# Graph network, second layer: six slots for gathered rows, indices copied further ahead, product pairs from the third eight

## The chip, the cores and the metric

The kernel runs on one core of one Trainium2 chip. The metric is the device time of one execution in microseconds (us), taken as the median of several runs. The core has a matrix engine (PE, whose weight loads are shown apart as PEld), a vector engine (DVE), an activation engine (ACT), GpSimd (POOL, which here issues the row gathers) and a queue engine (SP, which issues most DMAs). All hand work to each other with semaphores.

## The reference

Four message-passing layers over a graph of 6250 nodes with 128 features and 106250 edges (self loops included), edges sorted by destination. The second layer is the one that matters:

```python
# h = relu(layernorm(x)), deg = number of edges into each node
h = h @ W
msg = h[src] * (dinv[src] * dinv[dst])[:, None]
agg = segment_sum(msg, dst, num_segments=N)
x = x + relu(agg + b)
```

The kernel scales the rows first (table1 holds the normalized rows times dinv[src]), so that the sum over edges is a plain sum of gathered rows; the product with W and the other dinv follow behind it. Layer 0 is an edge MLP, layer 2 a normalized sum with source and destination exchanged, layer 3 a sum of silu(x[src] + edge attributes).

## The kernel before

Edges are cut into 119 groups of 896 (seven tiles of 128 edges). Because edges are sorted by destination, the destinations of a group lie in a window of 64 nodes whose start is read from a table.

The stage of the second layer does two things for each group c, in bodies that run side by side on the engines:

- **Counting** (for the third layer). DVE makes key masks for group c + 2 (`keyed`, lines 1483 to 1500, 16 instructions), PE multiplies them into a matrix of counts, destinations of the window by source nodes (`build`, line 1872, three passes), ACT copies each pass to `COUNT` (`copy_counts`, line 1032, semaphore `cb_copied`), and SP stores pairs of groups to memory: for groups 1, 5, 9, ... it first transposes by DMA (line 652), waits for it and then stores (line 655), for groups 3, 7, 11, ... it stores directly (line 647). PE also counts degrees (line 1892), which DVE adds up at the start of its body (`add_degrees`, line 1504).
- **Summing the messages.** In most groups by rows: POOL gathers the 896 rows of table1 with seven indirect DMAs (`gather1`, line 864) from indices that DVE copied (`source_indices1`, line 1478); PE multiplies them with a one-hot matrix of the destinations (`aggregate1`, line 1737), and DVE adds the result into the window of the sum (`add_window`, line 1233), then makes the one-hot matrix of a later group (line 1194). In two of every eight groups (2 and 3 of the eight) "by product": PE multiplies the counts of the pair with table1 itself, held in fast memory as three bf16 parts (`product1`, line 1911, 147 matmuls for the pair), with no gather. It runs in the body of group 4 of the eight.

Bodies come in three stretches (`over_eights`, line 464): the first 8 x FIRST_DENSE = 24 groups are written out and all go by rows; then a loop over eights 3 to 13, eight bodies a trip, with the product pairs; then groups 112 to 118, written out, by rows. So 97 groups are gathered.

The bf16 parts are made during the written-out groups, one chunk of the table (seven tiles) at a time, through one buffer `table_stage`. `part_step` gives the places: for chunk k SP loads it in group 3k (line 634) once the chunk before is finished; ACT copies the high part at the end of its body 3k (`high1`, line 1023); DVE subtracts it at the end of body 3k + 1 (`rest1`, line 1509) and ACT copies the middle part (`middle1`, line 1029); DVE makes the low part at the end of body 3k + 2 (`low1`, line 1515). ACT and DVE work in order, so a wait for a step of this chain holds all that is queued behind it.

Gathered rows have three slots (`rows_of`: the two GA buffers and one of A3), with one index buffer each. DVE copies the indices of a later group right behind the count at the start of a body, after waiting until the gather that read this index buffer has landed. POOL waits for the indices and for the aggregation that last read the slot (`e1_agg`). SP also reloads the kept rows of X for the next stage when it comes to group 112 (line 638).

Of the kernel before, what the change touches and what calls it, by code (L numbers as in the profile page):

```python
# [16 lines left out]
F = 128  # L17
# [35 lines left out]
FIRST_DENSE = 3  # L53
# [3 lines left out]
SLOTS = 3  # L57
# [31 lines left out]
class AtEight(At):  # L89
# [3 lines left out]
    def __init__(self, v, r8, known):  # L93
# [3 lines left out]
        if self.by_product:  # L97
            return
        if known is None:
            j = BY_ROWS.index(r8)  # L100
            self.m = len(BY_ROWS) * v + (8 - len(BY_ROWS)) * FIRST_DENSE + j
            self.slot, self.uses = j % SLOTS, 2 * v + 2 + j // SLOTS
            self.to_next = 4 if r8 in (0, 1) else 2
            self.to_slots_last = 5 if r8 in (4, 5, 6) else 3
        else:
            self.m = known if known < 8 * FIRST_DENSE else known - (GROUPS - GATHERED)
# [3 lines left out]
    def ahead_of_last(self, n):  # L110

        return self.known is None or self.m + n < GATHERED
# [29 lines left out]
def gnn_kernel(nc, x, src_g, dst_g, src_rows, dst_rows, edge_attr_128, edge_attr_64_t,  # L142
# [3 lines left out]
    with ctx:  # L146
# [55 lines left out]
        w_pq = sb("w_pq", [F, 2 * F])  # L202
        w_m2, w_m3 = sb("w_m2", [F, F]), sb("w_m3", [F, F])
        w_uh, w_ua, w_u2 = sb("w_uh", [F, F]), sb("w_ua", [F, F]), sb("w_u2", [F, F])
# [29 lines left out]
        idx_of, rows_of = idx + [sb("idx_more", [LANES, TG], I32)], GA + A3[:1]  # L234
# [46 lines left out]
        table_stage = sb("table_stage", [LANES, CH, F])  # L281
        dst_t = table_stage[:, :, :].rearrange("p g f -> p (g f)")[:, 0:TILES]
# [52 lines left out]
        tables_stored, counts1_in, counts4_in = (slot_sems(n) for n in ("tables_stored", "counts1_in", "counts4_in"))  # L335
        sums_in = slot_sems("sums_in")
        scale_row, scale_in, turned_scale = sem("scale_row"), sem("scale_in"), sem("turned_scale")
        beta_added = sem("beta_added")
# [13 lines left out]
        gathered1 = gathered + [sem("gathered_more")]  # L352
        PASS1 = PASS + (0,)
        USES = [(GATHERED - i + SLOTS - 1) // SLOTS for i in range(SLOTS)]
# [197 lines left out]
        def _(sp):  # L552
# [55 lines left out]
            def counts1(k, b, had):  # L608
                if had(2):
                    sp.wait_ge(n1a["agg"], k - 1)  # L610
                for i in range(2):
                    sp.dma_start(counts[b][i], stats[i:i + 1, k * CN:(k + 1) * CN].to_broadcast([F, CN])
                                 ).then_inc(counts1_in[b], 16)
# [1494 lines left out]
```

## Time and profile before

| | us |
|---|---|
| median of 3 runs | 4042.96 |
| lowest and highest | 4041.25, 4053.03 |
| the profiled execution's own time | 4047.91 |
| its span | 4046.2 |

| engine | busy us of the span | share |
|---|---|---|
| PE | 2790.2 | 69% |
| POOL | 2378.6 | 59% |
| DVE | 1731.1 | 43% |
| ACT | 892.1 | 22% |

The busy shares are means over stages with different limits: the first layer's edges (POOL's gathers at lines 805), the second layer's stage (from 1279 us to 2256 us), the third layer's matrix product (PE alone, from 2361 us to 2853 us) and the fourth layer's edges. Only the second layer's stage is touched. Its rows are read in the order of time; "issue" is idle time for which the profile names no other engine.

### The profile page before, as it was taken

How to read it: one execution, taken by the hardware profiler on the slowest of the kernel's cores; microseconds unless marked ns; L12 is line 12 of the kernel's file. 1: busy time of each engine (PE TensorE's matmuls, PEld its weight loads, DVE VectorE, ACT ScalarE, POOL GpSimd, SP SyncE). 2: the span in 40 equal slices, each digit the busy share in tenths (PEclk: the TensorE clock that was granted, in tenths of full speed). 3: DMA queues.
4: the chain of work that ended last, by engine and by line, in shares of the span. 5: the costliest groups of instructions: out<-in, count | busy, mean ns of one | idle time of the engine just before them, and what ended most of it. 6: DMA issues, size and time to landing. Idle time of an engine off the chain costs nothing.

```text
span 4046.2 us, 65608 instructions
## 1 busy us (share of the span) xinstructions
PE 2790.2 (69%) x20521; PEld 2184.3 (54%) x20521; DVE 1731.1 (43%) x4604; ACT 892.1 (22%) x1068; POOL 2378.6 (59%) x2436
## 2 busy tenths in 40 slices
PE   5887878788875678787787779999833433444434
PEld 4665656666654677787787634444533333333333
DVE  6444444444457677787787500000322222222222
ACT  3222222222224333343343400000311111111110
POOL 4777777777745666666666310000267777777775
PEclk8888888888887778998998789999855555555555
DMA  5444444444434778878879688889233333333333
GB/s 148 106 105 107 106 103 105 109 106 108 105 91 112 183 168 222 200 190 224 198 192 224 176 234 225 217 217 230 79 90 102 113 107 106 111 109 106 110 104 80
DMA packets 720437, 579.46 MB, mean 143 GB/s; under 512 B 435338, under 2 KB 649134, under 8 KB 712492
## 3 DMA queue, kind: packets, MB, share of 16 engines
q1 hardware_dynamic: 609164, 404.72, 38.6%
q0 software_dynamic: 75040, 153.83, 15.3%
q10 hardware_dynamic: 36096, 19.42, 1.7%
q8 instruction: 44, 0.72, 0.1%
q14 instruction: 93, 0.76, 0.1%
HBM read 354.32 MB, written 127.08 MB: 119 GB/s over the span
## 4 chain that ended last, share of the span: by engine, by line
PE 27%; POOL 26%; issue 18%; DMA 13%; DVE 10%; ACT 3%; DVEq 1%; SPq 1%; POOLq 0%; ACTq 0%; PEldq 0%
POOL GA L805 25%; PE PS L2002 12%; DMA GA<-table,idx 5%; DMA GA<-src_table,idx 4%; PE PS L1884 4%; DVE POOLED L1492 4%; PE PS L1737 2%; PE PS L1911 2%; DMA HT<-H 2%; ACT H L1040 2%; DVE POOLED L1647 2%; PE PS L1792 1%; PE PS L1702 1%; PE PS L1716 1%; DMA table_stage<-table 1%
## 5 line engine op out<-in xcount | busy, mean ns | idle before, releaser
L1737 PE MATMUL PS<-OH,POOLED 128*128 128x64 f32 x3780 | 632.9, 336 | 658.8 <-ACT POOLED L1132 646.9
L1737 PEld LDWEIGHTS PS<-OH,POOLED 128*128 128x128 f32 x3780 | 605.6, 250 | 687.6 <-ACT POOLED L1132 672.9
L805 POOL DMA_INDIRECT GA<-src_table,idx x833 | 791.3, 950 | 292.2 <-issue 260.6
L805 POOL DMA_INDIRECT GA<-table,idx x833 | 800.8, 961 | 270.8 <-issue 264.6
L864 POOL DMA_INDIRECT GA<-table,idx x455 | 431.7, 949 | 226.9 <-issue 151.5
L1884 PE MATMUL PS<-POOLED,HLO 128*128 128x154 f16 (+5 forms) x5831 | 455.2, 241 | 119.7 <-ACT H L1040 112.3
L1884 PEld LDWEIGHTS PS<-POOLED,HLO 128*128 128x128 f16 x5831 | 414.1, 108 | 134.1 <-ACT H L1040 125.1
L2002 PE MATMUL PS<-POOLED 128*128 128x512 f16 (+1 forms) x2340 | 477.3, 367 | 0.0
L1040 ACT ACTIVATE H<-PS 128x1344 f16<-128x1344 f32 x357 | 360.2, 1039 | 503.9 <-PE PS L1884 483.0
L2002 PEld LDWEIGHTS PS<-POOLED 128*128 128x128 bf16 x2340 | 221.7, 98 | 256.2 <-issue 1.3
L1492 DVE TENSOR_TENSOR POOLED<-PS,key 128x300 f16<-128x300 f16 x833 | 341.2, 410 | 33.0 <-issue 33.0
L1370 DVE TENSOR_TENSOR POOLED<-PS,r_mb 128x896 f32<-128x896 f32 x119 | 129.9, 1091 | 505.9 <-PE PS L1716 505.9
L1492 DVE TENSOR_TENSOR POOLED<-PS,key_late 128x288 f16<-128x288 f16 x833 | 332.9, 400 | 0.0
L1132 ACT ACTIVATE POOLED<-POOLED 128x896 f32<-128x896 f32 x119 | 113.0, 949 | 955.1 <-DVE POOLED L1647 955.1
L1233 DVE TENSOR_TENSOR ACC<-ACC,PS 128x64 f32 x357 | 78.3, 219 | 550.8 <-PE PS L1737 524.9
L900 POOL MEMSET ACC<- 128x6336 f32 x1 | 5.4, 5383 | 490.5 <-DVE HT L1630 490.5
L1792 PE MATMUL PS<-ident,GA 128*128 128x128 f32 x833 | 141.6, 320 | 203.1 <-DMA GA<-src_table,idx 203.1
L864 POOL DMA_INDIRECT POOLED<-table,idx_more x224 | 212.5, 949 | 103.8 <-issue 61.9
L980 ACT ACTIVATE POOLED<-POOLED 128x896 f32<-128x896 f32 x119 | 113.0, 949 | 557.2 <-DVE POOLED L1370 557.2
L1630 DVE SCALAR_TENSOR_TENSOR HT<-PS,ACC 128x896 f32<-128x896 f32 x7 | 7.2, 1084 | 515.4 <-PEq L2014 515.4
L1792 PEld LDWEIGHTS PS<-ident,GA 128*128 128x128 f32 x833 | 106.0, 160 | 219.4 <-DMA GA<-src_table,idx 219.4
L1716 PE MATMUL PS<-w_m,POOLED 128*128 128x128 f32 x1666 | 219.6, 284 | 1.1 <-ACT POOLED L974 1.1
(221 smaller groups left out, 3439.8 us busy)
## 6 DMA issues: line engine op xcount, KB each, us to landing
edge_counts<-HT SPq DMA_DIRECT2D x30, 1568.0 KB
edge_counts<-H SPq DMA_DIRECT2D x30, 1568.0 KB
POOLED<-in_edge_attr SPq DMA_DIRECT2D x119, 256.0 KB
POOLED<-edge_counts SPq DMA_DIRECT2D x30, 896.0 KB, 4.6
POOLED<-in_dst_rows SPq DMA_DIRECT2D x118, 224.0 KB, 3.7
POOLED<-in_edge_attr_t SPq DMA_DIRECT2D x118, 224.0 KB
POOLED<-in_edge_attr SPq DMA_DIRECT2D x118, 192.0 KB
GA<-table,idx POOLq DMA_INDIRECT x1288
```

The costliest lines, as they stand in the source:

```text
L805: pool.indirect_dma_start(out=GA[b][:, g, :], out_offset=None, in_=table, in_offset=bass.IndirectOffsetOnAxis(ap=idx[b][:, g:g + 1], axis= ...
L864: pool.indirect_dma_start(out=rows_of[a.slot][:, g, :], out_offset=None, in_=table1, in_offset=bass.IndirectOffsetOnAxis(ap=idx_of[a.slot] ...
L980: fn(A3[b][:, :, :], A2[b][:, :, :], ACT.Gelu_apprx_tanh).then_inc(e0["g2"], 1)
L1040: fn(COUNT[:, slot, SUB * subs[0]:SUB * (subs[-1] + 1), half:half + W] .rearrange("p (s h) d -> p s h d", h=SUB), built(PASS_BANKS[i][0], ...
L1132: fn(A3[b][:, :, :], A2[b][:, :, :], ACT.Silu).then_inc(e3["msg"], 1)
L1370: return v.tensor_tensor(A2[b][:, :, :], tiles(4), r_mb2[:, None, :].to_broadcast([LANES, TG, F]), ALU.add)
L1492: last = v.tensor_tensor(KEYED[b][:, at:at + n].rearrange("p (w two) -> p w two", two=2), IOTA16[:, 0:n].rearrange("p (w two) -> p w two", ...
L1716: last = mm(tiles(i)[:, j, :], stage[:, j, :], rhs, start=not on_bias, stop=not on_bias or closes(j))
L1737: last = mm(agg, rows[:, g, :], OH[b][:, g, :], start=(g == 0), stop=(g == TG - 1))
L1792: last = mm(tiles(2 * b)[:, g, :], GA[b][:, g, :], ident[:, :], start=False, stop=closes(g), is_transpose=True)
L1884: last = mm(built(at, 1)[:, 0, :, TILE_LOW[g]:TILE_END[g]], HLO[b][:, g, :], moving.rearrange("p (h d) -> p h d", d=d), start=g == 0, stop ...
L2002: done = mm(PS[:, at * 512:at * 512 + n], P2[i][:, part * F:(part + 1) * F], CT[i][:, to:to + n], start=False, stop=False)
```

## The change

- `FIRST_DENSE` goes from 3 to 2: groups 0 to 15 are written out, the loop runs over eights 2 to 13, so one more pair goes by product and 95 groups are gathered.
- Six slots for gathered rows instead of three (four of them, 0 to 3, with group 15 in slot 5, in the written-out groups). In the loop each of the six row groups of an eight has its own slot and its own index buffer. The new slots are the other A3 buffer, `table_stage` (from when the parts are finished), and the first layer's weights, which now lie in one tensor. 
- DVE copies indices at the end of a body instead of its start, three to four groups ahead, after a wait for the aggregation named by `slots_last`; POOL waits for the same.
- The parts of chunk k are made in groups 2k, 2k + 1 and 2k + 2 instead of 3k, 3k + 1 and 3k + 2.
- Two pairs of semaphores become one pair, one semaphore with its wait goes.

```diff
-FIRST_DENSE = 3
+FIRST_DENSE = 2
-SLOTS = 3
+SLOTS, EARLY_SLOTS, EARLY_USES = 6, 4, (4, 4, 4, 3, 0, 1)
...
         if known is None:
-            self.slot, self.uses = j % SLOTS, 2 * v + 2 + j // SLOTS
-            self.to_next = 4 if r8 in (0, 1) else 2
-            self.to_slots_last = 5 if r8 in (4, 5, 6) else 3
+            self.slot = BY_ROWS.index(r8)
+            self.uses = v - FIRST_DENSE + EARLY_USES[self.slot]
+            self.slots_last = c - (4, 4, 6, 6, 8, 8)[self.slot]
+        elif known < early:
+            self.m, self.slot, self.uses = known, known % EARLY_SLOTS, known // EARLY_SLOTS
+            if known == early - 1:
+                self.slot, self.uses = SLOTS - 1, 0
+            self.slots_last = known - EARLY_SLOTS
         else:
-            self.slot, self.uses = self.m % SLOTS, self.m // SLOTS
-            self.to_next, self.to_slots_last = 2, 3
+            self.m, i = known - (GROUPS - GATHERED), known - 8 * EIGHTS
+            self.slot = i % SLOTS
+            self.uses = EIGHTS - FIRST_DENSE + EARLY_USES[self.slot] + i // SLOTS
+            self.slots_last = known - (8 if i < 2 else 6)
...
         def part_step(a, step):
-            k, at = divmod(a.known, 3) if a.known is not None else (NCH, 0)
-            return k if k < NCH and at == step else None
+            if a.known is None or a.known < step or (a.known - step) % 2:
+                return None
+            k = (a.known - step) // 2
+            return k if k < NCH else None
...
+        rows_of = GA + A3 + [table_stage, first_w[:, :].rearrange("p (g f) -> p g f", f=F)]
...
             def gather1(a):
-                if a.had(SLOTS):
-                    pool.wait_ge(e1["agg"], a.c - a.to_slots_last + 1)
+                if a.had(EARLY_SLOTS):
+                    pool.wait_ge(e1["agg"], a.slots_last + 1)
+                if a.known is None and rows_of[a.slot] is table_stage:
+                    pool.wait_ge(p1["dve"], 2 * NCH)
...
+            def next_indices1(a):
+                if a.known is None:
+                    if a.r8 in (0, 1, 2, 3):
+                        nexts = [AtEight(a.eight, a.r8 + 4, None)]
+                    else:
+                        nexts = [AtEight(a.eight + 1, a.r8 - 5, None)] if a.r8 in (5, 6) else []
+                elif a.c < 8 * FIRST_DENSE:
+                    v, r8 = divmod(a.c + 3, 8)
+                    at = AtEight(v, r8, a.c + 3 if v < FIRST_DENSE else None)
+                    nexts = [] if at.by_product or not a.had(1) else [at]
+                else:
+                    nexts = [AtEight(EIGHTS, n - 8 * EIGHTS, n) for n in range(8 * EIGHTS + 2, GROUPS)
+                             if max(n - 4, 8 * EIGHTS) == a.c]
+                for n in nexts:
+                    dve.wait_ge(e1["agg"], n.slots_last + 1)
+                    source_indices1(n.c, n.slot)
...
             def edges1(a):
                 add_degrees(c)
-                if not a.by_product and a.had(1) and a.ahead_of_last(2):
-                    free = (a.slot + SLOTS - 1) % SLOTS
-                    dve.wait_ge(gathered1[free], 16 * TG * (PASS1[free] + a.uses + (a.slot > 0)))
-                    source_indices1(c + a.to_next, free)
                 if a.has(2):
                     keyed(c + 2, b, True)
...
                     one_hot1(c + 1, other, 4 if a.known is None and a.r8 in (3, 4) else 2)
+                next_indices1(a)
                 if part_step(a, 1) is not None:
                     rest1(part_step(a, 1))
```

## Rows read from the trace of the kernel before

**Rows 1.** one line, PE's product, in three windows: durations ns, first and last start us.
```profile
L1911 PE MATMUL PS<-H,X x55: 217/219/219, 1554.0 to 1557.0; 128*128 128x128 f16 x55
...
L1911 PE MATMUL PS<-H,X x55: 218/219/219, 1858.0 to 1861.0; 128*128 128x128 f16 x55
...
L1911 PE MATMUL PS<-H,X x44: 217/219/219, 2161.5 to 2163.9; 128*128 128x128 f16 x44
```

**Rows 2.** stretch of the sixth dense eight: length, busy us of PE, PEld, DVE, ACT, POOL.
```profile
1796.60:1858.00 61.40, 49.03 (x682) 47.02 (x680) 48.69 (x158) 24.23 (x24) 39.61 (x42) 0.92 0.82 206
```

**Rows 3.** order of time on POOL, two gathers behind each other.
```profile
1799.06 0.94 POOL L864 DMA_INDIRECT GA<-table,idx  x1 [5.84 <-DVE idx L1478]
...
1800.31 0.94 POOL L864 DMA_INDIRECT GA<-table,idx  x1 [0.30 <-issue]
```

**Rows 4.** who waited for whom, same eight: us in total, times, longest us.
```profile
DVE degree L1504 <- issue: 3.2, 1, 3.2
...
DVE POOLED L1492 <- issue: 2.9, 1, 2.9
...
PE PS L1737 <- DVE ACC L1233: 9.0, 4, 7.3
...
POOL GA L864 <- DVE idx L1478: 5.8, 1, 5.8
...
POOL POOLED L864 <- PE PS L1737: 3.5, 1, 3.5
```

**Rows 5.** order of time, chunk 1 of the parts: start us, us, instruction [idle before].
```profile
1314.74 0.38 SPq L634 DMA_DIRECT2D table_stage<-table  x1
...
1321.91 0.95 ACT L1023 ACTIVATE X<-table_stage 128x896 bf16<-128x896 f32 x1 [5.29 <-DMA table_stage<-table]
...
1332.53 0.95 ACT L1029 ACTIVATE X<-table_stage 128x896 bf16<-128x896 f32 x1 [6.12 <-DVE table_stage L1509]
...
1343.40 0.19 DVE L1504 TENSOR_TENSOR degree<-degree,PS 128x49 f32<-128x49 f32 x1
```

**Rows 6.** order of time, a held-up load, a clean one, and the last low part's end.
```profile
1337.55 10.03 SPq L652 DMA_TRANSPOSE HT<-H  x1
...
1354.01 0.43 SPq L634 DMA_DIRECT2D table_stage<-table  x1
...
1361.86 0.95 ACT L1023 ACTIVATE X<-table_stage 128x896 bf16<-128x896 f32 x1 [16.67 <-DMA table_stage<-table]
...
1383.37 0.38 SPq L634 DMA_DIRECT2D table_stage<-table  x1
...
1387.02 0.95 ACT L1023 ACTIVATE X<-table_stage 128x896 bf16<-128x896 f32 x1 [1.94 <-DMA table_stage<-table]
...
1500.22 0.20 DVE L1504 TENSOR_TENSOR degree<-degree,PS 128x49 f32<-128x49 f32 x1
```

**Rows 7.** groups of instructions, index copies, stage of layer two: busy us, mean ns.
```profile
L1478 DVE COPY idx<-srcI 128x7 int32 (+1 forms) x65 | 11.5, 179 | 14.7 <-ACT ACC L1014 8.2 <-DMA GA<-table,idx 6.3
```

**Rows 8.** order of time on DVE, counts that begin a group body.
```profile
1506.97 0.20 DVE L1504 TENSOR_TENSOR degree<-degree,PS 128x49 f32<-128x49 f32 x1
...
1513.07 0.20 DVE L1504 TENSOR_TENSOR degree<-degree,PS 128x49 f32<-128x49 f32 x1
...
1839.71 0.20 DVE L1504 TENSOR_TENSOR degree<-degree,PS 128x49 f32<-128x49 f32 x1
...
1859.31 0.20 DVE L1504 TENSOR_TENSOR degree<-degree,PS 128x49 f32<-128x49 f32 x1
```

**Rows 9.** order of time, end of the stage.
```profile
2239.24 8.46 SPq L652 DMA_TRANSPOSE HT<-H  x1
...
2244.66 0.94 POOL L864 DMA_INDIRECT GA<-table,idx  x1 [0.30 <-issue]
...
2252.54 3.25 PE L1737 MATMUL PS<-OH,GA 128*128 128x64 f32 x14 [7.62 <-DMA GA<-table,idx]
...
2255.92 0.22 DVE L1233 TENSOR_TENSOR ACC<-ACC,PS 128x64 f32 x1 [10.65 <-PE PS L1737]
```

More of the change, by code:

```diff
@@ L98, in __init__ @@
             return
+        early = 8 * FIRST_DENSE
         if known is None:
-            j = BY_ROWS.index(r8)
-            self.m = len(BY_ROWS) * v + (8 - len(BY_ROWS)) * FIRST_DENSE + j
-            self.slot, self.uses = j % SLOTS, 2 * v + 2 + j // SLOTS
-            self.to_next = 4 if r8 in (0, 1) else 2
-            self.to_slots_last = 5 if r8 in (4, 5, 6) else 3
-        else:
-            self.m = known if known < 8 * FIRST_DENSE else known - (GROUPS - GATHERED)
-            self.slot, self.uses = self.m % SLOTS, self.m // SLOTS
-            self.to_next, self.to_slots_last = 2, 3
-    def ahead_of_last(self, n):
-        return self.known is None or self.m + n < GATHERED
+            self.slot = BY_ROWS.index(r8)
+            self.m = len(BY_ROWS) * v + (8 - len(BY_ROWS)) * FIRST_DENSE + self.slot
+            self.uses = v - FIRST_DENSE + EARLY_USES[self.slot]
[5 more added lines that the diff above has]
+            self.slots_last = known - EARLY_SLOTS
+        else:
+            self.m, i = known - (GROUPS - GATHERED), known - 8 * EIGHTS
+            self.slot = i % SLOTS
+            self.uses = EIGHTS - FIRST_DENSE + EARLY_USES[self.slot] + i // SLOTS
+            self.slots_last = known - (8 if i < 2 else 6)
 class Steps:
@@ L200, in gnn_kernel @@
         sweep_node = sb("sweep_node", [LANES, SWEEPS])
-        w_pq = sb("w_pq", [F, 2 * F])
-        w_m2, w_m3 = sb("w_m2", [F, F]), sb("w_m3", [F, F])
-        w_uh, w_ua, w_u2 = sb("w_uh", [F, F]), sb("w_ua", [F, F]), sb("w_u2", [F, F])
+        first_w = sb("first_w", [F, 7 * F])
+        w_pq = first_w[:, 0:2 * F]
+        w_m2, w_m3, w_uh, w_ua, w_u2 = (first_w[:, i * F:(i + 1) * F] for i in range(2, 7))
         w_g, w_lin = sb("w_g", [F, F]), sb("w_lin", [F, F])
@@ L233, in gnn_kernel @@
         ER, A1, A2, A3 = (tiled(i) for i in range(1, 5))
-        idx_of, rows_of = idx + [sb("idx_more", [LANES, TG], I32)], GA + A3[:1]
+        idx_of = idx + [sb(f"idx_more{i}", [LANES, TG], I32) for i in range(SLOTS - 2)]
         DR = [ERf[b][0:W, :].bitcast(I32) for b in range(2)]
@@ L334, in gnn_kernel @@
         st = sems("st", "counted stored turned copied done")
-        tables_stored, counts1_in, counts4_in = (slot_sems(n) for n in ("tables_stored", "counts1_in", "counts4_in"))
+        tables_stored, counts_in = (slot_sems(n) for n in ("tables_stored", "counts_in"))
         sums_in = slot_sems("sums_in")
         scale_row, scale_in, turned_scale = sem("scale_row"), sem("scale_in"), sem("turned_scale")
-        beta_added = sem("beta_added")
         hs = sems("hs", "in done added")
@@ L351, in gnn_kernel @@
         PASS = ((GROUPS + 1) // 2, GROUPS // 2)
-        gathered1 = gathered + [sem("gathered_more")]
-        PASS1 = PASS + (0,)
-        USES = [(GATHERED - i + SLOTS - 1) // SLOTS for i in range(SLOTS)]
+        gathered1 = gathered + slot_sems("gathered_more", SLOTS - 2)
+        BEFORE1 = [16 * TG * n for n in PASS] + [0] * (SLOTS - 2)
+        USES = [AtEight(EIGHTS, i, 8 * EIGHTS + i).uses + 1 for i in range(LAST - 8 * EIGHTS + 1)]
+        USES = [max(u for i, u in enumerate(USES) if i % SLOTS == slot) for slot in range(SLOTS)]
         p1 = sems("p1", "loaded act dve")
@@ L1478, in source_indices1 @@
                 v.tensor_copy(idx_of[slot][:, :], of_group(srcI, c)).then_inc(e1["idx"], 1)
-            for i in range(SLOTS):
+            for i in range(EARLY_SLOTS):
                 source_indices1(i, i)
+            def next_indices1(a):
[14 more added lines that the diff above has]
+                    source_indices1(n.c, n.slot)
             def keyed(c, b, later):
@@ L1895, in aggregate1 @@
             def aggregate1(a):
-                pe.wait_ge(gathered1[a.slot], 16 * TG * (PASS1[a.slot] + a.uses + 1))
+                pe.wait_ge(gathered1[a.slot], BEFORE1[a.slot] + 16 * TG * (a.uses + 1))
                 pe.wait_ge(e1["onehot"], a.m + 1)
```

10 lines of the change are left out of this document (4 added, 6 removed).

## The prediction

> **What bounds the kernel now.** I read the slices of the page first, then the stage of the second layer alone: the table by stretches, who waited for whom, and the order of time. The stage runs from 1279 us to 2256 us in the profiled execution and has three parts with different limits.
>
> The dense eights. The product of one eight begins on PE at 1554.0 for the first, at 1858.0 for the sixth and at 2161.5 for the eleventh [rows 1]. That is (2161.5 - 1554.0) / 10 = 60.75 us an eight. In the eight from 1796.6 to 1858.0 DVE is busy 48.69 us, PE 49.03, POOL 39.61 [rows 2]. POOL's figure hides that it is nearly continuous: its gathers start 1.25 us apart (1799.06 and 1800.31, [rows 3]), so 42 of them fill 52.4 us, and the rest is two waits, 5.8 us for an index copy of DVE and 3.5 us for an aggregation of PE [rows 4]. But who waits for POOL? In this eight nobody: PE's rows there name DVE's window sum (9.0 us, 7.3 of it in one piece) and no gather [rows 4]. That 7.3 us follows from DVE, which in this eight stands for 3.2 and 2.9 us on "issue", once ahead of the first count of the next trip and once within its key masks [rows 4]. So the eight is DVE plus these two gaps up to its first group, then PE's chain up to the product. POOL is full but not on the path.
>
> The 24 written-out groups ahead of them are set by something else: one chain for the seven chunks of the bf16 parts of table1. At 1314.74 SP loads chunk 1, ACT copies its high part from 1321.91 (it stood 5.29 us for that DMA), it gets the first rest of DVE at 1332.53, and DVE has made the low part when the next count begins at 1343.40 [rows 5]. From the load's arrival to the low part: 1343.40 - 1321.91 = 21.5 us. These stages sit at the ends of two group bodies and block ACT, so PE, between them. Only two of the three groups given to a chunk are in those 21.5 us; the third runs while the load is under way. That third group is free today, and the change takes it out.
>
> **The change part by part.** All positions are in the time of the profiled execution, whose own 4047.91 us I compare with; it is 4.95 us above the median of the runs shown (4042.96), which I take off at the end.
>
> 1. Parts every two groups. The first low part ends at 1314.7 before and after: it is in group 2 both times. Then six chunks follow. Before: 1500.22 - 1314.74 = 185.5 us [rows 5, 6], of which 6 x 21.5 = 129.0 are the chain and 56.5 are load times with their queueing. Two of the loads were held up: a transposition of counts began at 1337.55 on SP's queue, SP came to the load only at 1354.01 (low part ready at 1343.4), and ACT got it at 1361.86, 16.7 us of standstill [rows 6]; the last chunk has the same. After: chunks 2, 4 and 6 are loaded in groups 4, 8 and 12, a long while behind any store: the clean case is 1383.37 to 1387.02, 3.65 us [rows 6]; I take 4.0. Chunk 1 keeps its 7.2 us [rows 5]. Chunks 3 and 5 are loaded in groups 6 and 10, right behind the transposition of groups 5 and 9. That one now starts some 5 us after the high part (as 1337.55 lies behind the middle part's 1332.53 [rows 5, 6]), takes 16.5 us to the load behind it (1337.55 to 1354.01, the slowest I saw), and so ends at 21.5, just when the low part is ready; the load then runs beside the store, 7.85 us (1354.01 to 1361.86) [rows 6]. Sum of loads 7.2 + 3 x 4.0 + 2 x 7.85 = 34.9 us (all clean: 22; all beside a store: 47). The index copies move from behind the count, where DVE waited for PE anyway, to ahead of the rest and low steps, where the chain runs: of 179 ns [rows 7] some 0.12 us is exposed, twice a chunk, 1.4 us in six. Chain 129.0 + 34.9 + 1.4 = 165.3 us: the last low part is done at 1480.0 instead of 1500.2. Gain 20.2 us, but with group 14 instead of group 20.
>
> 2. From the last low part to the first product. Before: 1554.0 - 1500.2 = 53.8 us for seven groups, with waits for gathers because POOL had been held back by its three slots. After, five groups: 15 and 16 at 6.75 us (1500.22 to 1506.97) and 6.1 us (1506.97 to 1513.07) [rows 6, 8], 17 to 19 as in a steady eight, 1859.31 - 1839.71 = 19.6 us [rows 8], less the 1.3 us by which the product starts ahead of that count (1858.0 against 1859.31) [rows 1, 8]: 31.1 us, hence 1511.1. With four slots POOL (7 x 1.25 = 8.75 us a group) is ahead of a chain that takes some 13.8 us a group, so I count no wait for a gather here; with the old ones still there it would be 41.
>
> 3. One dense eight more: product 108 follows product 20 by eleven eights, not ten: 11 x 60.75 = 668.3 us, so 2179.4 against 2161.5, 17.9 us later. Eight groups lose 14 gathers, 17.5 us of POOL, which were no one's wait; they gain a product of 49 tiles x 3 parts = 147 matmuls on PE and one more back edge with the 3.2 + 2.9 us of DVE standstill. Both are inside the 60.75.
>
> The trace shows DVE standing for nothing it names at each repeat of its loop. The Trainium skill, Runtime: NRT & Kernel Launch, section Instruction fetch mechanics, says that a taken branch to code outside the small window of fetched instructions stalls the engine for a fetch. By that rule moving eight groups from written-out code into the loop is a cost of its own, about 6 us; the trace agrees, and without it the sum would end near +10 instead of +16.
>
> 4. Six slots and earlier indices in the eights. POOL's two waits (9.3 us) go: the copies for row groups 4 to 7 come at the ends of bodies 0 to 3, those for 0 and 1 of the next eight at the ends of 5 and 6, and POOL, needing 52.4 us of 60.75, is never the last. The number of copies stays six and the wait ahead of each (aggregations that DVE has already seen through the window sum) is over when it comes. I take 0; from below -6 us an eight (DVE's 48.7 + 6.1 = 54.8 if everything else vanished), from above +0.5 (a copy with its wait newly exposed in each of two bodies). It is nearest to 0 because no row of the eight has anybody waiting for a gather.
>
> 5. The tail, groups 112 to 118. POOL's last gather starts at 2244.66, lands for PE at 2252.54 after a wait of 7.62 us, and the last sum is at 2255.92 [rows 9]. By the new copy order POOL idles ahead of group 108, whose indices come when body 104 ends: 1839.71 in the sixth eight [rows 8], so 2143.2 in the last one (303.5 us on, as the products). From there 11 groups x 8.75 end at 2239.5 at the earliest, against 2245.6; two short waits for indices on the way leave about 4 us. The last gather lands beside the transposition that began at 2239.24 [rows 9], so part of that is lost. I take -2 (0 to -8).
>
> The merged semaphores, the dropped beta wait and the weights in one tensor move no instruction: 0.
>
> Sum: +17.9 - 2 = +15.9, that is 4063.8 in the profiled execution's time, 4059 by the median.
>
> **The rivals.**
> - Faster: POOL is on the path after all. If the eight's 61 us come from the loop of index copy, gather and freed slot, removing it lets the eight fall to DVE's 54.8 us. Twelve eights x 5.95 = 71 us less, 4059 - 71 = 3988. For it: POOL's 52.4 + 9.3 us fill the eight exactly. Against: no PE wait for a gather in [rows 4]. From 1.3 us an eight it turns the sign. The Trainium skill's main page (Trainium Kernel Development and Optimization, Best Practices) advises buffering so that transfers overlap compute; by that alone one would pick this case.
> - No difference: loads all clean (-13 against my 34.9) or the tail giving its full 8: +3 to +8, 4048.
> - Clearly slower: the written-out part isn't helped. Transpositions of groups 5 and 9 still delay the loads, each to the 18.5 us of 1343.4 to 1361.86 (+21), and the wait for gathers stays at entry (41 against 31.1, +10): up to +47, middle 4085. For it: my margin in step 1 is nothing. Against: it needs every transposition to be slower than the slowest I used.
> - The change doesn't do what it says: the product pair of the third eight must wait for parts not yet there. Parts are done with group 14, product at group 20, so under 2 in 100.
>
> **How the numbers follow.** Forecast 0.50 (its own range +8 to +24, 4051 to 4067), no difference 0.28, faster 0.14, clearly slower 0.08. No change and 0.3% (12.1 us) can't be told apart by much; of the forecast's cases a fifth lie below 12.1. Slower 0.40 + 0.08 = 0.48, same 0.10 + 0.28 = 0.38, faster 0.14. The range 4034 to 4080 leaves out most of the faster case and the worst of the slower one, and takes in 3 us either way from loads, entry and the eights.
>
> **What would show it.** Step 1: the low parts two groups apart and about 25.5 to 29.5 us apart, last near 1480. Step 2: product 20 near 1511 with no PE wait for a gather. Step 3: products 60.75 us apart, twelve of them, with both DVE gaps in each. Step 4: POOL's waits moved to the stretch ahead of row group 4, no change in the interval. Step 5: last sum near 2272. It is wrong if the interval falls under 59.5, or if the two gaps in DVE multiply or vanish (3 us an eight is 36 us in all, more than the whole forecast).

## The result and the profile after

The changed kernel takes 4013.41 us (median of 4 runs, 4010.49 to 4016.03), the kernel before 4043.33 us (median of 4). The ratio is 0.9922, 95% interval [0.9909, 0.9934]: 0.8% faster, where 4059 us, slower, was forecast. The profiled execution of the changed kernel took 4016.03 us with a span of 4014.3 us.

The stages of the two profiled executions, us (a count is DVE's instruction that begins a group's body):

| stretch | before | forecast | after | off by |
|---|---|---|---|---|
| start of the second layer's stage (not touched) | 1278.3 | 1278.3 | 1283.2 | +4.9 |
| to the first low part | 36.5 | 36.5 | 36.6 | +0.1 |
| first to last low part | 185.5 | 165.3 | 156.8 | -8.5 |
| to the first product | 53.8 | 31.1 | 30.0 | -1.1 |
| first to last product pair | 607.5 | 668.3 | 634.5 | -33.8 |
| last product to last sum | 94.4 | 92.4 | 90.5 | -1.9 |
| from there to the end (not touched) | 1790.3 | 1790.3 | 1782.6 | -7.7 |

So most of the miss, 33.8 of 48 us, is one term: the dense eights. The first and the last product pair of after, in the order of time (start us, us; compare [rows 1]; the view of the first ended within the product, hence x60, and only the starts are used):

```profile
1506.66 3.51 PE L1931 MATMUL PS<-H,X 128*128 128x128 f16 x60
...
2141.17 5.52 PE L1931 MATMUL PS<-H,X 128*128 128x128 f16 x96
```

(2141.17 - 1506.66) / 11 = 57.68 us an eight instead of 60.75. One eight of after, from product to product: length, busy us of PE, PEld, DVE, ACT and POOL, granted clock, DMA share, GB/s (compare [rows 2]):

```profile
1675.74:1734.92 59.18, 48.08 (x683) 46.08 (x681) 48.35 (x157) 24.12 (x24) 39.59 (x43) 0.94 0.72 209
```

and who waited for whom in it (us in total, times, longest; compare [rows 4]):

```profile
POOL POOLED L871 <- DVE idx_more L1483: 6.6, 3, 6.0
...
PE PS L1757 <- DVE ACC L1240: 6.0, 4, 4.4
DVE degree L1527 <- issue: 4.7, 1, 4.7
...
POOL GA L871 <- DVE idx L1483: 1.4, 1, 1.4
```

DVE's work is what it was (48.35 against 48.69 us). POOL's wait for an aggregation (3.5 us before) is gone, its wait for indices is not (6.0 us in one piece). And of DVE's two standstills on "issue" there is one. DVE's rows around the jump back of its loop show it in two eights running:

```profile
1648.12 0.61 DVE L1201 TENSOR_TENSOR OH<-PS,dst_rel 128x448 f32<-128x448 f32 x1
1651.69 0.21 DVE L1527 TENSOR_TENSOR degree<-degree,PS 128x49 f32<-128x49 f32 x1 [2.95 <-issue]
...
1705.59 0.61 DVE L1201 TENSOR_TENSOR OH<-PS,dst_rel 128x448 f32<-128x448 f32 x1
1710.89 0.21 DVE L1527 TENSOR_TENSOR degree<-degree,PS 128x49 f32<-128x49 f32 x1 [4.69 <-issue]
```

In the kernel before each trip had two (at three of the ten jumps back the first was short, 0, 0.8 and 1.8 us):

```profile
1646.82 0.21 DVE L1504 TENSOR_TENSOR degree<-degree,PS 128x49 f32<-128x49 f32 x1 [2.95 <-issue]
1652.27 0.39 DVE L1492 TENSOR_TENSOR POOLED<-PS,key 128x450 f16<-128x450 f16 x1 [3.07 <-issue]
```

Added up over nine eights that lie wholly in the loop (from the count of group 32 to that of group 104), from DVE's rows: an eight is 60.92 us before, of which 48.8 DVE's work, 5.7 the long gaps on "issue" (2.5 at the jump back, 3.2 in the key masks) and 6.4 other waits, PE's above all; after it is 58.11 us, of which 48.4 work, 3.7 the one gap and 6.0 other waits. Of the 2.8 us, 2.0 are the gaps: the second one went and the first grew by 1.2.

The second row of that fence is DVE's eighteenth instruction behind the count, some 20 instructions into the trip (instructions that only wait or compute addresses are counted here and have no row). Nothing in the code of the key masks changed. What changed is where the loop lies: with one written-out eight less, the built program has 1509 DVE instructions ahead of the loop and not 1718. This is the point that the experiments begin with.

### The profile page after: what moved, and what is told of

It is laid out like the page before. It is cut to its first block, busy times and chain, and to the rows that moved or that the text cites. A ratio compares the mean times of both kernels' runs of the same rounds, so it can differ in the third digit from the quotient of the medians.

```text
span 4014.3 us, 66030 instructions
## 1 busy us (share of the span) xinstructions
PE 2794.4 (70%) x20640; PEld 2182.7 (54%) x20640; DVE 1725.5 (43%) x4600; ACT 890.9 (22%) x1068; POOL 2360.2 (59%) x2422
## 4 chain that ended last, share of the span: by engine, by line
PE 27%; POOL 26%; issue 19%; DVE 11%; DMA 11%; ACT 3%; DVEq 2%; POOLq 0%; SPq 0%; ACTq 0%; PEldq 0%
POOL GA L810 24%; PE PS L2022 12%; DVE POOLED L1515 5%; DMA GA<-src_table,idx 5%; DMA GA<-table,idx 4%; PE PS L1904 4%; PE PS L1931 2%; PE PS L1757 2%; ACT H L1047 2%; DVE POOLED L1667 2%; PE PS L1812 1%; PE PS L1722 1%; PE PS L1736 1%; PE PS L1723 1%; DMA HT<-H 1%
## 5 line engine op out<-in xcount | busy, mean ns | idle before, releaser
L1757 PE MATMUL PS<-OH,POOLED 128*128 128x64 f32 x3794 | 650.2, 342 | 647.3 <-ACT POOLED L1139 636.7
L1757 PEld LDWEIGHTS PS<-OH,POOLED 128*128 128x128 f32 x3794 | 623.0, 256 | 675.2 <-ACT POOLED L1139 661.9
L810 POOL DMA_INDIRECT GA<-table,idx x833 | 795.7, 955 | 271.4 <-issue 265.8
L1904 PE MATMUL PS<-POOLED,HLO 128*128 128x154 f16 (+5 forms) x5831 | 447.0, 238 | 127.5 <-ACT H L1047 118.7
L1904 PEld LDWEIGHTS PS<-POOLED,HLO 128*128 128x128 f16 x5831 | 405.6, 106 | 142.4 <-ACT H L1047 131.6
L871 POOL DMA_INDIRECT GA<-table,idx x245 | 232.0, 947 | 121.9 <-issue 70.4
L1736 PE MATMUL PS<-first_w,POOLED 128*128 128x128 f32 x1764 | 232.2, 284 | 8.8 <-ACT POOLED L1006 7.7
```

The lines of the kernel that those rows point to most:

```text
L810: pool.indirect_dma_start(out=GA[b][:, g, :], out_offset=None, in_=table, in_offset=bass.IndirectOffsetOnAxis(ap=idx[b][:, g:g + 1], axis= ...
L871: pool.indirect_dma_start(out=rows_of[a.slot][:, g, :], out_offset=None, in_=table1, in_offset=bass.IndirectOffsetOnAxis(ap=idx_of[a.slot] ...
L1736: last = mm(tiles(i)[:, j, :], stage[:, j, :], rhs, start=not on_bias, stop=not on_bias or closes(j))
L1757: last = mm(agg, rows[:, g, :], OH[b][:, g, :], start=(g == 0), stop=(g == TG - 1))
L1904: last = mm(built(at, 1)[:, 0, :, TILE_LOW[g]:TILE_END[g]], HLO[b][:, g, :], moving.rearrange("p (h d) -> p h d", d=d), start=g == 0, stop ...
```

## The experiments

They ran in three batches of four, each on one chip with the kernel before beside it, and a ratio is to that one. Two theories stood at the start. Place theory: the interval fell because DVE's loop code lies elsewhere, and the second gap went with that. Slot theory: it fell because POOL is no longer held up by three slots. Each expectation is quoted where its run is told. The time of an eight is always the mean in the profiled execution from the count that begins body 4, the one with the product, of the loop's first trip to that of its last.

**Both kernels with the other's code place.** Increments of a semaphore on which nobody waits were put into DVE's written-out code ahead of the loop (47 in e1, 209 in e2), and the remainder to 256 behind it. The expectations suppose that a limit which matters comes every 256 instructions; no run here shows that spacing, only what the chosen places did:

```diff
                 add_degrees(c)
+                if a.known is not None:
+                    if a.c < 8 * FIRST_DENSE:
+                        fillers = 1 + (23 if a.c == 8 * FIRST_DENSE - 1 else 0)
+                    ...
+                    for _ in range(fillers):
+                        part_from_waits(dve)
```

> The kernel before, with 47 do-nothing semaphore increments of DVE among the written-out groups ahead of its loop of eights and 209 behind it, so that the loop's first instruction stands at the same place modulo 256 instructions as in the changed kernel. Place theory (the eight lost a DVE standstill within the masks only because the loop's code moved against a boundary of 256 instructions): the standstill of 2.9 us goes, the interval of products falls from 60.75 to about 57.7 us, ten intervals give -30 us, so about 4013 us (ratio 0.9925). Slot theory (the interval fell because POOL no longer waits for indices and slots): interval 60.75, ratio 1.000 to 1.002.

> The changed kernel, with 209 do-nothing semaphore increments of DVE among the written-out groups ahead of its loop and 47 behind it, so that the loop's code starts where the kernel before had it modulo 256. Place theory: the second standstill of DVE comes back, about 20 instructions behind the loop's start, interval 60.7 us, eleven of them +33 us, and up to 5 us for the fillers: 4046 to 4052 us, ratio 1.001 to 1.002. Slot theory: interval 57.7, ratio 0.992 to 0.994.

e1: 4029.45 us, 0.9941 [0.9923, 0.996]. The kernel before gains 0.6% by empty instructions. DVE's only long gap on "issue" is then at the jump back (mean 3.6 us):

```profile
1646.38 0.21 DVE L1504 TENSOR_TENSOR degree<-degree,PS 128x49 f32<-128x49 f32 x1 [3.86 <-issue]
...
1705.12 0.21 DVE L1504 TENSOR_TENSOR degree<-degree,PS 128x49 f32<-128x49 f32 x1 [4.11 <-issue]
```

e2: 4043.3 us, 0.9968 [0.9956, 0.9981], an eight 59.32 us. The changed kernel gets the second gap and loses more than half its gain:

```profile
1708.30 0.21 DVE L1527 TENSOR_TENSOR degree<-degree,PS 128x49 f32<-128x49 f32 x1 [2.98 <-issue]
...
1713.65 0.45 DVE L1515 TENSOR_TENSOR POOLED<-PS,key 128x550 f16<-128x550 f16 x1 [2.64 <-issue]
```

**One part of the change alone.** e3 is the kernel before with the third eight in the loop and the parts every second group, three slots and the old copies; e4 is the changed kernel with `FIRST_DENSE = 3` and the parts every third group, so six slots alone.

```diff
-FIRST_DENSE = 3
+FIRST_DENSE = 2
...
-            self.slot, self.uses = j % SLOTS, 2 * v + 2 + j // SLOTS
+            self.slot, self.uses = (j + 1) % SLOTS, 2 * v + 1 + (j + 1) // SLOTS
```

> The kernel before with the third eight in the loop and the parts every two groups, but with three slots and the old index copies. Its DVE loop happens to start within one instruction of the place that the changed kernel has modulo 256. Place theory: interval 57.7 us as in the changed kernel, no second standstill; the entry to the loop and the tail keep waits for gathers, so 4013 to 4025 us (ratio 0.993 to 0.996). Slot theory: interval 60.75 us, 4050 to 4062 us (ratio 1.002 to 1.005).

> The changed kernel with its six slots and early indices, but the third eight written out again and the parts every three groups. Its DVE loop happens to start within one instruction of the place of the kernel before modulo 256. Place theory: both standstills of DVE stay, interval 60.7 us; only entry and tail gain: 4025 to 4043 us (ratio 0.996 to 1.000). Slot theory: interval 57.7, ten of them -30 us and entry and tail besides: 4000 to 4013 us (ratio 0.989 to 0.9925).

e3: 4042.33 us, 0.9969 [0.9958, 0.998]; chain of parts 157.9 us, an eight 58.86. e4: 4028.88 us, 0.9942 [0.9921, 0.9963]; an eight 59.80. By its length of code e3 has the new place and e4 the old one, which sorts the six kernels (us an eight):

| | old place, two gaps | new place, one gap |
|---|---|---|
| three slots | 60.78 (before) | 58.61 (e1), 58.86 (e3) |
| six slots | 59.32 (e2), 59.80 (e4) | 57.80 (after) |

The place is worth 1.5 to 2.2 us an eight, the slots 0.8 to 1.5. Neither theory alone has the whole. That e3 and e4 together would make 0.9969 x 0.9942 = 0.991, close to the change's 0.9922, looks like two parts that each do their work; but what e3 gains in its eights is the place, which an edit that does nothing gives as well (e1). The table leaves out one kernel that it can't hold: e8 below, with six slots at the new place, takes 60.00 us.

**DVE's code written out for all eights**, which takes the jump back away: e5 is the changed kernel, e6 the kernel before.

```diff
-            over_eights(dve, edges1)
+            for c in range(8 * FIRST_DENSE):
+                edges1(AtEight(c // 8, c % 8, c))
+            for v8 in range(FIRST_DENSE, EIGHTS):
+                for r8 in range(8):
+                    edges1(AtEight(v8, r8, None))
+            for c in range(8 * EIGHTS, GROUPS):
+                edges1(AtEight(c // 8, c % 8, c))
```

> The changed kernel with DVE's part of the loop of eights written out (4464 instructions in place of one trip of 372 taken twelve times; the other engines keep their loops). Place theory (both standstills come from the jump back): no gap over 2 us with no named cause remains in the eights; the first interval of the changed kernel, which has none, is 53.6 us, so twelve eights save some 11 x 4.2 = 46 us: 3970 us on the chip of the first result, ratio 0.980 to 0.983. Slot theory: the standstills are not DVE's code but something that it shares with POOL's gathers; written out they stay, ratio 0.991 to 0.997.

> The kernel before with DVE's part of the loop of eights written out. Place theory: DVE's two gaps go (5.7 us in an eight); the interval falls to 54 to 55 us as long as POOL with three slots (52.4 us of gathers and its waits for index copies and slots) does not take over: ratio 0.985 to 0.987. If three slots now bind, the interval stays at 56 to 58 us with PE or DVE waiting for gathers, ratio 0.989 to 0.993: then the six slots are worth something only in a kernel without the standstills. Slot theory: ratio 0.998 to 1.000.

e5: 3964.39 us, 0.9805 [0.9788, 0.9821], an eight 52.64 us: the best kernel of this study, 1.2% better than the changed one. e6: 4043.67 us, 0.9994 [0.9984, 1.0003], an eight 60.58 us: no gap on "issue" at the trip's start either, and nothing won. In e5 three gaps of 2.9 us are still put down to "issue", against the expectation; all three stand ahead of the window sum (line 1240) and end 0.4 us behind the start of the product's last matmul, with no instruction packet in them, so they are a wait for PE that the profile doesn't name. Two eights of e5 in stretches (columns as above):

```profile
1635.30:1687.70 52.40, 45.71 (x682) 43.64 (x681) 47.99 (x158) 24.15 (x25) 39.12 (x42) 1.00 0.87 236
1687.70:1740.30 52.60, 45.92 (x683) 43.85 (x683) 48.20 (x159) 24.18 (x25) 39.80 (x43) 1.00 0.88 229
```

42 gathers 1.25 us apart [rows 3] make 52.4 us: POOL never stops and is now the bound. DVE's work is nearly as long (48 us). Here the six slots are worth 8 us an eight, where in the kernels with a loop they were worth one.

**Two more places and a moved copy.** e7 is the changed kernel with 122 empty instructions ahead of the loop; in e8 the index copies of bodies 0 to 3 stand right behind the count again, as in the kernel before.

```diff
                 add_degrees(c)
+                if a.known is None and a.r8 in (0, 1, 2, 3):
+                    next_indices1(a)
...
-                next_indices1(a)
+                if not (a.known is None and a.r8 in (0, 1, 2, 3)):
+                    next_indices1(a)
```

> The changed kernel with 122 do-nothing semaphore increments of DVE ahead of the loop and 134 behind it: the loop then lies on three pieces of 256 instructions, as in the kernel before, but the first boundary comes 106 instructions behind its start instead of 19. If only the distance of the next boundary matters (the fetch of the next piece has the time of 106 instructions, about 17 us), there is one gap an eight and the interval is 57.8 us: ratio equal to that of the changed kernel, 0.991 to 0.994. If the number of pieces matters (three do not stay at hand, two do), the second gap is back and the interval is 59.3 us as in the shifted one: ratio 0.995 to 0.998.

> The changed kernel with the index copies of bodies 0 to 3 of an eight back at the start of the body, right behind the count. The aligned kernel with three slots had 58.6 us an eight, the changed one 57.8. If that 0.8 us is where the copies stand on DVE (ahead of the masks in bodies 0 and 1, where DVE is the one that PE waits for), the interval goes to 58.3 to 58.6 us, +6 to +9 us in all, ratio 0.993 to 0.995. If it is the slots or POOL's rhythm, it stays at 57.8 us, ratio as the changed kernel's, 0.991 to 0.993.

e7: 4038.4 us, 0.9982 [0.9972, 0.9993], an eight 59.74. e8: 4044.58 us, 0.9995 [0.9983, 1.0007], an eight 60.00. Both have one long gap in an eight, at the jump back, but of 5.2 and 4.9 us on average, not 3.7, and both took longer an eight than either branch of their expectations said. (Two averages in the expectations of e9 and e10, 4.07 and 4.02 us, divide ten gaps by nine; they are 3.7 in the changed kernel and 3.6 in e1.) e8, whose loop starts at the same place as the changed kernel's, gives its whole gain back:

```profile
1658.85 0.21 DVE L1527 TENSOR_TENSOR degree<-degree,PS 128x49 f32<-128x49 f32 x1 [4.86 <-issue]
...
1718.88 0.21 DVE L1527 TENSOR_TENSOR degree<-degree,PS 128x49 f32<-128x49 f32 x1 [4.89 <-issue]
```

What a standstill is, the packets of the instruction queue show. The DMA view of a short window counts them (queue: packets, MB, share). In the kernel before one starts in each gap, at 1644.2:1645.2 and at 1650:1651; these are the view's lines for the two windows:

```profile
q14 instruction: 1, 0.01, 1.9%
...
q14 instruction: 1, 0.01, 1.9%
```

With the packets' own start times: in the kernel before 0.97 us behind the beginning of the gap of 2.95 us and 1.19 us behind that of 3.07 us; in the changed kernel 0.83 us into the gap of 2.95 and 2.59 us into the gap of 4.69. So the gap ends about 2 us behind the packet's start: 2.95 - 0.97, 3.07 - 1.19, 2.95 - 0.83, 4.69 - 2.59 are 1.98, 1.88, 2.12 and 2.10. In all long gaps on "issue" at these two points, in before, after, e1 to e4 and e7 to e10, it is 1.75 to 2.14 us. I read this as DVE waiting for 8 KB of instructions. That the packets are DVE's fits the count: five start in the changed kernel's trip from 1651.7 to 1710.9, and two in e5's eight from 1635.3 to 1687.7, where only DVE's code is another.

What makes a gap longer is the time until its packet starts. In many long ones another instruction packet had just been under way: in the changed kernel's gap of 4.69 us one started 0.58 us ahead of it; in e8 one starts within 0.5 us of the beginning of every gap and the one that counts at 2.6 to 3.1 us; in e7's of 5.35 us one 1.28 us into it and the one that counts at 3.23. But four of e1's gaps, 4.08 to 4.35 us, had none in the 3.8 us ahead of them or inside but the one that counts. That DVE stands at the jump back at all is in line with the rule of the Trainium skill (Runtime: NRT & Kernel Launch, section Instruction fetch mechanics) that a taken branch out of the fetched window forces a DMA fetch before execution goes on, and that kernels therefore prefer full unrolling; e5 agrees, with 52.64 against 57.80 us an eight.

**The place by design, and what "six slots" is made of.** A third theory, the Fetch theory of the next expectations, says that each standstill is a read of instructions, and that a second read begun near the jump back lengthens it. e9 and e10 put the start of the loop 36 and 83 instructions further on, which by that theory keeps such a second read away. e11 is e3 with DVE written out (three slots against e5's six). e12 is e5 with each index copy two groups ahead instead of three to four (in the written-out groups too, not shown):

```diff
-                    if a.r8 in (0, 1, 2, 3):
-                        nexts = [AtEight(a.eight, a.r8 + 4, None)]
+                    if a.r8 in (2, 3, 4, 5):
+                        nexts = [AtEight(a.eight, a.r8 + 2, None)]
                     else:
-                        nexts = [AtEight(a.eight + 1, a.r8 - 5, None)] if a.r8 in (5, 6) else []
+                        nexts = [AtEight(a.eight + 1, a.r8 - 6, None)] if a.r8 in (6, 7) else []
...
```

> The changed kernel with 36 increments of a semaphore nobody waits for (empty instructions of DVE) in DVE's code ahead of the loop over the eights and 220 behind it, so that the loop starts 36 instructions further on. A third theory, the Fetch theory, stands beside the two of before: each standstill of DVE is a read of instructions from memory. In the traces so far one 8 KB packet of the instruction queue q14 starts inside every such gap, and the gap ends 2.0 to 2.1 us behind the start of that packet. The packet starts 0.8 to 1.0 us behind the beginning of the gap (gap 2.95 us) if no other instruction packet is under way, and 2.2 to 3.2 us behind it (gap 4.3 to 5.4 us) if one for the code that follows the loop was started just ahead of the jump back or behind it. By this theory the new place puts both neighbouring page limits some 50 instructions away from the jump: the gap at the jump back is 2.9 to 3.1 us in every eight instead of 4.07 on average, there is no second gap, an eight takes 56.5 to 57.0 us (57.80 before) and the kernel is 9 to 14 us faster than the changed kernel measured on its own, some 4000 us, 0.989 of the kernel before. If instead the gap's length comes from the other transfers (the stores of the counts), it stays at 3.5 to 5 us and the eight at 57.5 to 59 us, 4010 to 4025 us.

> The kernel before (three slots) with 83 empty instructions of DVE ahead of its loop over the eights and 173 behind it, which puts the loop at the same place against the page limits as in e9_after_64. Fetch theory: one gap of 2.9 to 3.1 us in every eight. If DVE's own work sets the interval, it falls to 57.4 us (58.61 with the gap of 4.02 of e1_before_shifted) and the kernel takes 4018 us, 0.994 of the kernel before less 0.003. If three slots have a limit of their own that lies at 58 to 60 us (Slot theory), nothing is won against e1_before_shifted: 58.5 to 60.5 us an eight, 4029 to 4045 us. The second is the likelier, since e6_before_unrolled with no gap at all took 60.58 us an eight.

> The kernel of e3_dense_only (three slots, third eight in the loop, parts every second group, indices copied as before) with DVE's code written out for all eights. It differs from e5_after_unrolled by the slots and the indices alone. Slot theory: PE waits for gathers in every eight, as in e6_before_unrolled: 60 to 61 us an eight, 8 us more than the 52.64 of e5_after_unrolled, 11 x 8 = 88 us in all, 4040 to 4055 us. If six slots mattered only by the accident of where the code lies, it would come out like e5_after_unrolled: 52.6 to 54 us an eight, 3960 to 3980 us.

> The kernel of e5_after_unrolled (six slots, DVE written out) with one edit: the indices of a gathered group are copied two groups ahead of it and not three to four. It tells whether the slots alone lift the limit or the earlier indices with them. If the slots alone do it, nothing changes: 52.6 us an eight and 3964 us. If the indices matter too, POOL waits for DVE's copies of them, above all at the bodies 2 and 3 whose copies are for the groups 4 and 5 (two groups take DVE 11 to 12 us, a group's gathers take POOL 8.7 us): 54 to 58 us an eight, 3980 to 4020 us. I hold the first for a little less likely than the second.

e9: 4028.47 us, 0.9941 [0.9922, 0.9959]. The interval of the profiled execution came out as the Fetch theory said (56.55 us), the time did not, and the interval did so by luck. That execution was the fastest of six (4007.65 us, the others 4023 to 4037), and four of its trips began without a long gap (52.7 to 55.9 us from first count to first count; in the changed kernel one trip did, 53.6 us); the theory had 2.9 to 3.1 us in every trip. In the four eights behind the last of these the gaps are 3.03, 3.12, 4.44 and 4.61 us and the eights 56.6 to 59.0. In the gap of 4.44 us, which ended at 1980.56, no other instruction packet had been in the way: the last one ahead of the one that counts started at 1969.

```profile
1640.71 0.21 DVE L1527 TENSOR_TENSOR degree<-degree,PS 128x49 f32<-128x49 f32 x1 [3.06 <-issue]
...
1980.56 0.21 DVE L1527 TENSOR_TENSOR degree<-degree,PS 128x49 f32<-128x49 f32 x1 [4.44 <-issue]
```

So a packet in the way makes a gap long, but it isn't the only thing that does, and choosing the place bought nothing over the changed kernel (0.9922). e10: 4033.92 us, 0.9951 [0.9933, 0.9968], one gap of 3.2 to 3.7 us in each eight and yet 59.08 us an eight, no better than e1 with its 3.6 (58.61): three slots have a limit of their own near 59.

e11: 4066.61 us, 1.0036 [1.0023, 1.0048], an eight 61.36 us. With e5 it is the cleanest comparison: in this stage the same code but for the slots and the places and waits of the copies, which come as one, 8.7 us an eight. Who waited in 120 us of e11, rows of POOL and of PE:

```profile
POOL POOLED L866 <- DVE idx_more L1480: 9.3, 2, 5.5
POOL GA L866 <- PE PS L1745: 7.7, 2, 3.8
...
PE PS L1745 <- DMA POOLED<-table,idx_more: 13.5, 2, 7.1
```

POOL waits 3.8 us in each eight for PE to free a slot and 4 to 5.5 us for a copy of DVE, and here PE waits 7.1 us for a gather, which it did not in [rows 4]. POOL's 52.4 us and these two waits are the 61 us.

e12: 4132.09 us, 1.0195 [1.0172, 1.0219], an eight 65.9 us. I held a cost a little likelier than none and put the eight at 54 to 58 us; the cost is 13 us. One ring carries it, in each eight. In the order of time on PE, DVE and POOL:

```profile
1696.38 3.22 PE L1763 MATMUL PS<-OH,GA 128*128 128x64 f32 x14 [7.88 <-DMA GA<-table,idx]
...
1699.74 0.22 DVE L1240 TENSOR_TENSOR ACC<-ACC,PS 128x64 f32 x1 [5.46 <-PE PS L1763]
1699.88 0.16 DVE L1483 COPY idx_more<-srcI 128x7 int32<-128x7 int32 x1
1700.90 0.95 POOL L871 DMA_INDIRECT POOLED<-table,idx_more  x1 [12.13 <-DVE idx_more L1483]
```

POOL was through with the gathers of group 1 at 1688.8 (1700.90 - 12.13) and had no indices for group 4. PE got group 1's rows 7.6 us later, DVE stood behind PE for the window sum, and only behind that comes the copy for group 4. Landing, aggregation, sum and copy lie in a row, and POOL is idle through all of them; its slots are free. So an index copy in the wrong body costs more than the six slots give (65.9 us against e11's 61.36 with three slots).

That does not say what copying earlier is worth, for e12 has not the places of the kernel before. There the indices for groups 4 and 5 are copied at the start of bodies 0 and 1, in the changed kernel at the end of bodies 0 and 1, a body later, and in e12 at the end of bodies 2 and 3, later still. Only those for groups 6 and 7 come earlier by the change (end of bodies 2 and 3 instead of the start of 4 and 5); those for 0 and 1 of the next eight keep their time (end of 5 and 6, start of 6 and 7). No run has six slots with the old places of all six copies, so how the 8.7 us divide between slots and copies is not shown. e8 has the old places for groups 4 and 5 in the looped kernel and lost by it; why is open too.

## Why the prediction was wrong

Step 1, the chain of parts, was right in mechanism; its size was off. The loads took 24.7 us in all and not 34.9. I had sized the transposition ahead of chunks 3 and 5 by the slowest one seen, 16.5 us from its start to the load (16.1 to the store ahead of that), and the load beside the store by 7.85 us [rows 6]. In the changed kernel:

```profile
1346.70 0.36 SPq L639 DMA_DIRECT2D table_stage<-table  x1
1350.50 0.95 ACT L1030 ACTIVATE X<-table_stage 128x896 bf16<-128x896 f32 x1 [9.99 <-DMA table_stage<-table]
1355.64 7.54 SPq L657 DMA_TRANSPOSE HT<-H  x1
...
1365.79 0.35 SPq L660 DMA_DIRECT2D edge_counts<-HT  x1
1372.78 0.36 SPq L639 DMA_DIRECT2D table_stage<-table  x1
1376.23 0.95 ACT L1030 ACTIVATE X<-table_stage 128x896 bf16<-128x896 f32 x1 [9.64 <-DMA table_stage<-table]
```

From transposition to store 1365.79 - 1355.64 = 10.15 us, the store is issued 7 us ahead of the load, and the load takes 3.45 us instead of 7.85 (the one of chunk 5 takes 3.99). The other two transpositions of this stretch took 10.15 us as well. Chunk 1's load, put at 7.2 us, took 5.4. POOL starts 5 gathers beside this transposition, 7 in the same stretch of e3 (11.6 us) and 14 beside the one of 16.1 us in the kernel before; that its length depends on them was not tried. e3 has the same chain (157.9 us), so it belongs to the two-group steps and not to the slots.

Step 2 held in its number, 30.0 us against 31.1, and only in part for its reason. I had said that with the old slots it would be 41 us, for gathers that come late. e3 and e11, with three slots and the parts every two groups, took 31.7 and 30.6 us from the last low part to the first product. What counts there is that five groups lie between and not seven. The slots do help where the parts are made every three groups: e4 needs 46.6 us for this way where the kernel before needs 53.8.

Step 3, one eight more, is right as a count of products, and "Both are inside the 60.75" is the sentence that failed. I took the 3.2 + 2.9 us of standstill as a property of the loop. They belong to where its code lies: e1 took one of them away from the kernel before with empty instructions. I had named this as the point at which the forecast breaks ("if the two gaps in DVE multiply or vanish") and had not given it a rival or a price in the range. A third of the standstill vanished, 2.0 of 5.7 us an eight, and that is 2.0 of the 2.8 us by which the eight got shorter, 22 us in eleven.

The use that I made of the Trainium skill's rule, a cost of 6 us for eight groups moved into the loop, was right in kind: each jump back in the changed kernel costs DVE 2.95 to 4.69 us, and only the first doesn't (53.6 us). What I left out is the place, and it isn't the whole of the wrong sign either: e2, the changed kernel at the old place with both gaps, is still 0.3% faster than the kernel before, at 59.32 us an eight. The move in place is worth 1.5 of the 3.1 us by which the eight was missed (59.32 against 57.80), and about as much is step 4.

Step 4, "I take 0", failed too, by 0.8 to 1.5 us an eight. "No row of the eight has anybody waiting for a gather" was true and no proof. POOL's 52.4 + 9.3 us filled the eight exactly because two loops of equal length lay on each other: DVE's work with its gaps, and the ring from index copy to gather to aggregation to freed slot. Taking one away shows the other. e6 and e11 take DVE's gaps away and stay at 60.6 and 61.4; e5 takes both away and falls to 52.6, POOL's own 52.4. The rival "POOL is on the path after all" had the right reason for its floor, but its price (5.95 us an eight) is had only with the gaps gone. I also held POOL's waits to go with six slots; the one for indices stayed, 6.0 us, now behind DVE's standstill, since the copy for group 4 stands at the end of body 0. The description of the change calls all copies earlier; that one comes a body later than before.

Step 5 held: -3.9 us against -2.

Of the 47.8 us (48.0 by the table's rounded lines) between the forecast in the profiled execution's time (4063.8) and 4016.03, the eights are 33.8, the chain and the way in 9.6, the tail 1.9, and 2.8 net come from stages that the change doesn't touch. These stages scatter like that in kernels that leave them as they are: the stage of the second layer began between 1275.4 and 1283.9 us in the fourteen profiled executions, and what follows it took 1782.6 to 1798.3 us in all but e12.

What stays open. First, what delays the packet that ends a gap when no other instruction packet is in the way (e1, e9). The stores of the counts keep the DMA engines busy then, but no run leaves them out. Second, why three slots take 58.6 to 58.9 us an eight with DVE's loop (e1, e3) and 60.6 to 61.4 without any gap (e6, e11): PE's waits for gathers come to under 1 us an eight in the first and to some 6 us in the second, and what makes the gathers land late isn't known. Third, why moving four copies back to the start of their bodies (e8) costs 2.2 us an eight, and how the worth of the slots divides between the slots and the places of the copies.

## What to carry to other kernels

When an engine's busy time plus its waits just fill the interval, it is a second limit as long as the first, even if nobody is seen waiting for it; price a change to it as what it brings alone and what it brings with the first limit gone (here 1 and 8 us an eight, slots and copies together). Look for idle time on "issue" at the jump back of a long loop and at fixed places behind it: it moves and doubles with the length of the code ahead, so time an edit at more than one code place before you credit the edit, or write the loop out. More slots pay only with the indices that fill them in time: with the copies for groups 4 and 5 put at the end of bodies 2 and 3, six slots were slower than three.

## What the runs showed of the hardware

- DVE's loop of some 372 instructions stands for up to 5.35 us at its jump back (2.95 to 4.69 in the changed kernel), and at some code places for another 2.1 to 4.25 us some 20 instructions into the trip (e2, e4, before). An 8 KB packet of the instruction queue starts in each gap of over 2 us at these points, which ends 1.75 to 2.14 us later. Written out, the same work has no gap on "issue" at either point (e5, e6).
- Empty instructions of DVE ahead of a loop changed a 4 ms kernel by 0.6%, faster (e1), and by 0.5 to 0.6%, slower (e2, e7).
- In e5's denser eights PE's granted clock reads 1.00, against 0.94 and 0.92 in those of the changed kernel and of before [rows 2]. PE is busy 45.7 us there against 48.1 for the same matmuls, at the full level of 2.4 GHz.
